# A recommendation tower: one field of the first batch gathered rather than made by one-hot products

### What does this kernel compute?

```
e = stack([tbl_f[ids[:, f]] for f in 0..25], axis=1)
combined = concatenate([e, r_dense_x[:, None, :]], axis=1)
z = einsum('bfd,bgd->bfg', combined, combined)[:, TRIU_I, TRIU_J]
h = concatenate([z, r_dense_x], axis=1)
h = maximum(h @ W_top1 + b_top1, 0)
h = maximum(h @ W_top2 + b_top2, 0)
y = h @ W_top3
```

### What was edited?

The constant `NX` counts the one-hot fields of batch 0 that are gathered instead. It goes from 0 to 1: for the first four tiles GpSimd gathers 18 fields instead of 17, the rows of field 25 landing in slot 0 of `oh_last`, and TensorE turns them with the first fill of each of those tiles. The ninth spread of ids, the ninth set of one-hots and the ninth set of products leave the ramp. The ninth table is still loaded and split, as the later batches need it. Some conditions that left out waits known to be met are taken away too, and the row-picking matrix has another place.

```diff
-NX = 0
+NX = 1
 NA = NO - NX
...
         return (S[0:4] + A[0:1] + S[4:5] + A[1:2] + S[5:6] + T[0:1] + A[2:3] + S[6:7] + T[1:2] + A[3:4] + S[7:8]
-                + T[2:3] + A[4:5] + S[8:9] + T[3:4] + A[5:6] + T[4:5] + A[6:9] + [("P", 0)]
-                + O[0:1] + G[0:1] + PL + G[1:2] + O[1:2] + G[2:4])
+                + T[2:3] + A[4:5] + T[3:4] + A[5:6] + T[4:5] + A[6:8] + [("P", 0)] + O[0:1] + G[0:1] + PL + G[1:2] + O[1:2] + G[2:4])
...
-        pick_row = tab_hi[0:NA, NO - 2:NO, :, :].rearrange("p m k d -> p (m k) d")[:, 2 * OH_K - NA:2 * OH_K, :]
+        pick_row = tab_hi[0:NA, NO - 1, 0:NA, :]
...
-                if n > 0 and chunks[0] == 0 and not (b == 1 and m in (3, 4, 6) or b > 1 and m in (1, 2, 3, 4, 6)):
-
+                if n > 0 and chunks[0] == 0:
                     pe.wait_ge(prod_free, n)
...
-                if n == 0:
+                if n < 4:
 
                     pe.wait_ge(spread_copied, NA)
                     pe.wait_ge(lo_ready, NO)
...
-                if t >= BT and (t + 1) % BT:
-
-                    bank_clear(("Z", t))
+                bank_clear(("Z", t))
...
-                            if q[1] + 1 < NO:
-                                copy_halves(q[1] + 1)
+                            copy_halves(q[1] + 1)
```

### What does the profiler show before the change?

One profiled execution on the slowest core, in us unless ns is written; L12 is line 12 of the kernel. 1 busy time (PEld: TensorE's weight loads), 2 busy tenths in 40 slices (PEclk: granted clock), 3 DMA queues, 4 the chain that ended last, 5 costly groups with the idle time before them and its releaser, 6 DMA issues.

```text
span 369.8 us, 12008 instructions
## 1 busy us (share of the span) xinstructions
PE 334.7 (90%) x5353; PEld 239.9 (65%) x5353; DVE 238.6 (65%) x405; ACT 190.5 (51%) x288; POOL 264.8 (72%) x280
## 2 busy tenths in 40 slices
PE   4999889879899999699999999899998798989867
PEld 2677667657668666467687747567686554558766
DVE  6889999977999659277898938387793130110320
ACT  6578645463536355436444544546444625356443
POOL 7777777777777777777777777777777777777500
PEclk9999999999999999989999999999999699999999
DMA  7999224333253322234344332233221211212100
GB/s 189 260 262 241 58 76 113 80 89 88 73 116 91 91 67 78 60 95 100 81 102 99 80 84 73 62 100 99 79 57 53 60 52 50 60 50 59 46 4 2
DMA packets 23941, 33.07 MB, mean 89 GB/s; under 512 B 6400, under 2 KB 17410, under 8 KB 23890
## 3 DMA queue, kind: packets, MB, share of 16 engines
q0 software_dynamic: 8704, 17.84, 18.4%
q1 hardware_dynamic: 15186, 14.47, 16.3%
HBM read 32.28 MB, written 0.01 MB: 87 GB/s over the span
## 4 chain that ended last, share of the span: by engine, by line
PE 84%; ACT 9%; issue 4%; DVE 2%; POOL 0%; POOLq 0%; DVEq 0%; ACTq 0%
PE prod L464 19%; PE prod L466 17%; PE gram L492 15%; PE back L548 8%; PE back L552 6%; PE front L437 5%; ACT ct L663 4%; PE back L527 3%; PE prod L548 2%; PE prod L552 2%; ACT h L688 1%; DVE z L798 1%; PE prod L449 1%; PE gram L474 1%; PE prod L527 1%
## 5 line engine op out<-in xcount | busy, mean ns | idle before, releaser
L404 POOL DMA_INDIRECT gat<-in_tbl,idx x272 | 262.7, 966 | 83.1 <-issue 82.2
L784 DVE TENSOR_SCALAR ring<-idb,rowid 125x516 fp32r<-125x516 int32 x216 | 145.2, 742 | 9.2 <-PE prod L466 8.6
L464 PE MATMUL prod<-ring,tab_hi 125*128 125x512 f32 x280 | 115.5, 412 | 4.2 <-ACT oh_last L642 1.6
L466 PE MATMUL prod<-ring,tab_lo 125*128 125x512 f32 x280 | 111.3, 397 | 0.0
L791 DVE COPY z<-gram 128x216 f32<-128x216 f32 x32 | 12.2, 381 | 105.3 <-PE gram L492 104.5
L663 ACT COPY ct<-front 128x512 f32<-128x512 f32 (+1 forms) x80 | 70.9, 951 | 10.0 <-PE front L437 9.6
L464 PEld LDWEIGHTS prod<-ring,tab_hi 125*128 125x128 f32 x280 | 53.2, 190 | 21.1 <-DVE ring L784 4.5
L492 PE MATMUL gram<-ct 128*32 128x27 f32 x4096 | 56.3, 197 | 10.0 <-issue 4.7
L492 PEld LDWEIGHTS gram<-ct 128*32 128x32 f32 x4096 | 46.8, 110 | 28.0 <-issue 20.9
L466 PEld LDWEIGHTS prod<-ring,tab_lo 125*128 125x128 f32 x280 | 53.3, 190 | 10.3
L437 PE MATMUL front<-ident,gat 128*128 128x128 f32 x272 | 41.1, 278 | 6.5 <-ACT ct L663 6.5
(11 more groups left out here) (84 smaller groups left out, 221.7 us busy)
## 6 DMA issues: line engine op xcount, KB each, us to landing
idb<-in_ids_t SPq DMA_DIRECT2D x27, 258.0 KB
gat<-in_tbl,idx POOLq DMA_INDIRECT x272
oh<-in_tbl SPq DMA_DIRECT2D x3, 448.0 KB
oh<-in_dense_t SPq DMA_DIRECT2D x4, 256.0 KB, 3.2
gat<-in_tbl SPq DMA_DIRECT2D x2, 448.0 KB
h<-in_tbl SPq DMA_DIRECT2D x2, 448.0 KB
w1z<-in_w SPq DMA_DIRECT2D x1, 702.0 KB
w2s<-in_w SPq DMA_DIRECT2D x1, 512.0 KB
```

What stands on the lines that cost most here:

```text
L404: nc.gpsimd.indirect_dma_start(out=gat[:, t % GS, i, :], out_offset=None, in_=tables[GATHERED[i]][:, :], in_offset=bass.IndirectOffsetOnAx ...
L464: nc.tensor.matmul(prod[:, :], tab_hi[0:OH_P, m, k, :], ring[0:OH_P, k, 0:SB], start=(k == 0), stop=False)
L466: nc.tensor.matmul(prod[:, :], tab_lo[0:OH_P, m, k, :], ring[0:OH_P, k, 0:SB], start=False, stop=(k == OH_K - 1)).then_inc(used, 1)
L784: nc.vector.tensor_scalar(ring[0:OH_P, k, :], idb[0:OH_P, n % IDB, :, 0:IW], rowid[0:OH_P, k:k + 1], None, ALU.is_equal).then_inc(built, 1)
```

### How fast was the old version?

| what | value |
|---|---|
| median of 3 runs | 374.03 us (370.02 to 375.62) |
| time of the profiled execution | 371.67 us |
| its span | 369.8 us |
| TensorE (PE) busy | 334.7 us, 90% |
| GpSimd (POOL) busy | 264.8 us, 72% |
| VectorE (DVE) busy | 238.6 us, 65% |
| ScalarE (ACT) busy | 190.5 us, 51% |
| 272 gathers on GpSimd | 262.7 us busy, 83.1 us idle ahead of them, 82.2 us of it "issue" |

### What was predicted before the run?

VectorE and TensorE were taken to pace batch 0's ramp, GpSimd's gathers the end: -4 us in the ramp, lost again waiting for the last tile's gathers, +0.2 us in sum; forecast 374.2 us, range 371.0 to 377.5 us.

### Faster or slower?

Change in run time: +0.48%.

With the change the kernel took 374.61 us (median, 371.53 to 376.4) against 373.46 us (369.23 to 377.02) for the kernel before in the same comparison: ratio 1.0048, 95% interval 1.0026 to 1.007. It is slower, by 1.8 us as the ratio has it and by 1.15 us between the medians. The profiled executions have spans of 371.3 us (mean granted clock of TensorE 0.982) and 369.8 us (0.986).

What follows compares the result with a forecast made beforehand.

Steps and rivals of the forecast that it cites:

- the ramp loses one round and TensorE comes out of it some 4 us earlier: Ramp of batch 0: one round of 4.66 us goes, four transposes of some 0.15 us return; TensorE about 4 us earlier.
- GpSimd issues without a gap, so that nothing later absorbs four more gathers: GpSimd's stream: gathers go back to back at 1.25 us, issue the only reason between them even at 346.52 and 347.78 us.
- they cost 5.0 us: Four more gathers, one before each of the first four tiles: GpSimd's last gather starts 5.0 us later, near 352.8 us.
- TensorE's lead is lost again in a new wait for gathers: The -4 us gained in the ramp is lost in a new wait for gathers: +0.2 us at the end.
- this wait lies in the last tile, where the slack is 4 us: Last tile: the last transposes began at 354.12 us, some 4 us after their rows landed; that slack is used up.
- the slower outcome would come from early gathers of over 1.25 us and bunched copies in the last tiles: Early gathers over 1.25 us, late rows delaying transposes, ScalarE's copies bunching: 3 to 4 us, 377.5 us; over 2% slower 0.03.
- the last rows of the kernel before land by 350.3 us: End of the gather stream: last DMA burst lies up to about 350.3 us; after the change rows land near 355.3 us.
- a column turned by 355.6 us and copied in 0.4 us lets the interactions start near 356.2: Last tile after the change: last single column transposed by 355.6 us, copied in some 0.4 us, interactions start near 356.2 us.

### Why was the prediction right, and where it went wrong?

The kernel became slower, by 1.15 us between the medians (ratio 1.0048, 1.0026 to 1.007), where no measurable change was forecast (+0.2 us). The time itself, 374.61 us against 374.2, lay in the range; that it came so close is partly luck, as the forecast was built on a median of three runs, 374.03 us, and the kernel before took 373.46 us in the comparison. **The main cause is the gather stream of GpSimd:** it runs back to back nearly from start to end, four more gathers in the ramp put it 4.35 us later at the fourth fill (group of up to four transposes) of tile 12, and in the kernel before TensorE came to that fill only 2.8 us after its rows had become usable. The difference, 1.55 us, is what the fill is late by in the traces (1.56 us), and it stays to the end (1.5 us between the spans). So the 4.7 us that TensorE gained in the ramp are waited away.

- *That the ramp loses one round and TensorE comes out of it some 4 us earlier.* Right: the last products of batch 0 are copied 5.1 us earlier, and in tile 2 TensorE is 4.7 us ahead.
- *That GpSimd issues without a gap, so that nothing later absorbs four more gathers.* Right. Four spare gathers added to the kernel before made it slower, ratio 1.0109 (1.0051 to 1.0167); the change with plain loads in place of its four gathers took 369.89 us, ratio 0.9961 (0.9913 to 1.001), and the whole change 1.0048.
- *That they cost 5.0 us.* A little large: 4.35 us at tile 12 and 4.2 us at the last gather. In the ramp most gathers beside the one-hots made from float ids take longer, mostly 1.16 to 1.28 us, than those beside the table splits and the later one-hots, 0.94 us; the change takes one such set of one-hots away. The sum for this is an estimate: most sets lengthen two gathers, by about 0.3 us each, so 0.6 us less than 5.0. With four spare gathers added to the kernel before, and all nine sets left in, the stream was 5.63 us later; one gather of 2.47 us is part of that.
- *That TensorE's lead is lost again in a new wait for gathers.* Right as to the mechanism: 8.7 us of such waits in the trace (over the whole kernel, part of them in time that TensorE had gained), none before.
- *That this wait lies in the last tile, where the slack is 4 us.* **This is the step that failed.** The slack was read in one place, at the end of the stream, and taken for the slack of the whole stream. That slack was there, and in the last tile nothing waits for a gather. The tightest place is tile 12, with 2.8 us at its fourth fill and 2.5 us at the fifth: its first four fills stand one behind the other with no products between them, so its fourth fill is asked for 4.2 us behind its first, while three fills of gathers take 15 us. With four gathers fewer ahead of tile 12 the kernel took 371.52 us, with four fewer behind it 375.24 us, though the last gather started at the same time in both (347.2 us); part of that difference lies in low clock behind tile 12. Put into the sum, 4.35 - 2.8 us gives +1.6 us in place of +0.2.
- *That the slower outcome would come from early gathers of over 1.25 us and bunched copies in the last tiles.* Some gathers in the ramp did go at 1.5 to 1.6 us, but in the kernel before too, and the four together cost less than 5 us; no bunching in the last tile was seen.
- *That the last rows of the kernel before land by 350.3 us, and that a column turned by 355.6 us and copied in 0.4 us lets the interactions start near 356.2.* Two slips of 0.4 and 0.2 us: the last burst of the DMA strip ends at 349.9 us (22 slices of 0.45 us from 340), and 355.6 + 0.4 is 356.0. Neither bears on the step that failed.

How much of the net loss is clock was not settled. At a mean granted clock of 0.986 the kernel before spanned 368.9 us (median of nine runs) and the kernel after 370.4 (four), at 0.982 371.5 and 371.3 (six each), at 0.977 373.4 (seven) and 372.9 (nineteen): of these levels the change costs time only at the highest, and fewer of its runs got there, 4 of 36 against 11 of 29 (taken at different times). With plain loads in place of the four gathers the kernel spanned 367.0 us at 0.986 (four runs) and 368.9 at 0.977 (two), so the gathers take the gain away at either clock. One reading, which no trace here tests, is that a run of the kernel before which loses time to a low clock ahead of tile 12 comes to its fourth fill later and has more than 2.8 us of room there. Whether the waits also make low clocks more frequent is open too.

### What carries over to other kernels?

A stream that hardly ever waits sets a pace of its own: moving work onto it moves everything behind it, even if its engine shows 72% busy, as the 0.30 us between its instructions here absorbed nothing. Its slack has to be read at every place where somebody takes from it, by the time that rows are usable and not by the end of the issuing row, and the smallest one counts, here the tile whose consumers are asked for in the quickest order. A gain on the other engine is worth no more than that slack, and a shift of the stream costs the shift less the slack, whatever was gained elsewhere. And where one kernel's time moves with the granted clock from run to run, two kernels are compared at every level that both reached, not at one.

### What did the runs show of the hardware?

TensorE's clock fell to its lower level, 1.2 GHz, in stretches of 3 to 10 us, and the two longest waits on a gather after the change stood next to one each. Windows of the trace after (busy us of PE, PEld, DVE, ACT, POOL with counts, then granted clock, DMA share, GB/s):

```profile
115.00:120.00 5.00, 2.67 (x17) 2.12 (x16) 4.97 (x10) 2.68 (x4) 3.78 (x5) 1.00 0.45 105
120.00:124.00 4.00, 3.45 (x12) 2.66 (x11) 1.95 (x3) 1.41 (x2) 3.08 (x4) 0.57 0.35 76
...
287.00:291.00 4.00, 1.40 (x7) 1.40 (x8) 0.00 (x0) 0.24 (x1) 3.02 (x4) 0.57 0.20 53
291.00:297.00 6.00, 5.16 (x134) 3.39 (x134) 0.38 (x1) 4.00 (x6) 4.53 (x5) 0.50 0.23 57
297.00:300.00 3.00, 3.00 (x33) 1.14 (x35) 0.00 (x0) 0.12 (x1) 2.33 (x3) 0.87 0.19 51
```

The engine had waited 2.33 us before the first, and was inside the wait of 4.07 us when the second began. The kernel before has a stretch at 289 to 296 us too, behind a wait of 2.17 us on ScalarE; in the run with plain loads in place of the four gathers there was none here:

```profile
287.00:291.00 4.00, 3.63 (x133) 2.42 (x134) 0.38 (x1) 2.90 (x4) 3.08 (x4) 1.00 0.22 53
291.00:297.00 6.00, 5.93 (x139) 3.13 (x138) 2.07 (x2) 1.03 (x2) 4.49 (x5) 1.00 0.23 59
```

From the last fill of tile 12 to the first of tile 13 that trace takes 12.0 us, against 14.3 us before and 14.0 us after: by this comparison a stretch at half the clock costs some 2 us here, and before and after pay it alike. The trace of the kernel before with four spare gathers has two more stretches, near 317 and 365 us, that the traces before and after lack: it is 2.2 us behind the kernel before ahead of the first (its fill at 315.51 us), 3.6 behind it (328.62), 3.7 ahead of the second (357.84) and 4.9 at the end. Why a run has them or not was not settled.

The length of a gather's row goes with what VectorE does beside it. After the change VectorE makes one-hots from float ids from 40.28 to 43.53 us, splits a table from 43.45 to 44.73 and makes one-hots from integer ids from 44.65 us on. GpSimd's timeline beside it:

```profile
40.44 1.23 POOL L402 DMA_INDIRECT gat<-in_tbl,idx  x1 [0.30 <-issue]
41.98 1.28 POOL L402 DMA_INDIRECT gat<-in_tbl,idx  x1 [0.30 <-issue]
43.56 0.94 POOL L402 DMA_INDIRECT gat<-in_tbl,idx  x1 [0.30 <-issue]
44.80 0.94 POOL L402 DMA_INDIRECT gat<-in_tbl,idx  x1 [0.30 <-issue]
```

Two gathers lie beside the one-hots from float ids (1.23 and 1.28 us), one beside the split of the table and one beside the one-hots from integer ids (0.94 us each). Not every gather beside float ids is longer: the first to lie beside a set can take 0.97 us (at 21.79 us), and the longest takes 1.68 (at 32.92). The Trainium skill ("SBUF — State Buffer", section "SBUF: two separate sides") says that GpSimd is locked out of the port pair that it shares with VectorE, and cannot write descriptors, while VectorE runs an operation in a mode that uses two ports. The trace agrees in that one kind of VectorE operation makes gathers longer. The row of 3.25 us is eight operations of some 0.41 us, so the 0.3 us added is less than one of them; no run here took the one cause apart from others.
